# Order of the first stage: row statistics, weight scaling and loads of x moved between engines

## The diff under test

The loads of x for tile 1 are issued right behind those of tile 0; those of tiles 2 and on come from GpSimd's queue in two halves, and wait for GpSimd's and VectorE's reading of the buffer. The scaling of the second weight halves moves from GpSimd to VectorE. Statistics: for tiles 0 and 1 VectorE takes half the row blocks with bn_stats; the rest of `stat`, the inverse root by four Newton steps included (ScalarE's Sqrt and VectorE's reciprocal before), and all of `xn` move to GpSimd. Gates f and o have rings of 8 buffers up to chunk 40 (4 before, and from there on). Transposes and R of tile 1 stand ahead of chunk 4, the f products of chunks 4 to 7 ahead of their o products. For later tiles xr and xn are spread otherwise over the chunks, R of tile 7 follows chunk 44, the W1 loads start at chunk 48 (47 before), and the two small sort matmuls write a transpose bank.

```diff
-SUMS_FROM = {3: 11, 4: 16, 5: 22, 6: 28, 7: 34}
+SUMS_FROM = {3: 12, 4: 17, 5: 23, 6: 29, 7: 35}
-RT = SUMS_FROM[7] + 12
+RT = SUMS_FROM[7] + 9
-W1_AT = RT + 1
+W1_AT = RT + 4
+def ring(n):
+    return n % 8 if n < DEEP else n % 4          # DEEP = 40
...
# SyncE
-                store_xn(0)
-                sy.wait_ge(d_wi, 16)
-                load_x(1)
-                sy.wait_ge(d_wo[1], 16)
-                load_x(2)
+                for half in range(2):
+                    sy.dma_start(
+                        out=x_buf[1][:, 2 * half * D:2 * (half + 1) * D].rearrange("p (s d) -> p s d", s=2),
+                        in_=xin[TT + 256 * half:TT + 256 * (half + 1), :].rearrange("(s p) d -> p s d", p=128),
+                    ).then_inc(d_x1[half], 16)
+                sy.wait_ge(g_norm, 2)
...
# GpSimd
-                def scale_half(dst, landed):
-                    g.wait_ge(landed[1], 16)
-                    for k in range(KC):
-                        at = slice(k * D + TT, (k + 1) * D)
-                        g.tensor_scalar(dst[:, at], dst[:, at], norw_cm[:, k:k + 1], None, OP.mult)
-                    g.drain().then_inc(g_w, 1)
+                def stat(t):
+                    q, qi = stt[t % 2], stt_i[t % 2]
...
+                    g.tensor_scalar(qi[:, 0:8], qi[:, 20:28], -0.5, ROOT_SEED, OP.mult, OP.add)
+                    g.drain()
+                    for step in range(4):
+                        g.tensor_tensor(w, r, r, OP.mult)
+                        g.drain()
+                        g.tensor_tensor(w, w, q[:, 20:28], OP.mult)
+                        g.drain()
+                        g.tensor_scalar(w, w, -0.5, 1.5, OP.mult, OP.add)
+                        g.drain()
+                        g.tensor_tensor(r if step < 3 else q[:, 20:28], r, w, OP.mult)
+                        g.drain()
+                    g.drain().then_inc(g_stat, 1)
+                def make_xn(t, sub):
+                    q = stt[t % 2]
...
+                    g.tensor_scalar(xn[:, sub * D:(sub + 1) * D], x_buf[t % 2][:, sub * D:(sub + 1) * D],
+                                    q[:, 8 + sub:9 + sub], q[:, 20 + sub:21 + sub], OP.subtract, OP.mult)
+                def load_x(t, half):
+                    g.wait_ge(v_xr, t - 1)
+                    g.wait_ge(g_norm, 2 * (t - 2) + half + 1)
...
+                stat(0)
+                for sub in range(SUB):
+                    make_xn(0, sub)
+                for half in range(2):
+                    load_x(2, half)
                 for n in range(NT * KC):
                     fmax(n)
                     if n == EARLY - 1:
-                        g.wait_ge(d_cst, 32)
-                        scale_half(wfT, d_wf)
-                        scale_half(woT, d_wo)
+                        stat(1)
+                        make_xn(1, 0)
...
# TensorE
                 do_W()
+                for k in range(3):
+                    do_T(1, k)
                 do_R(0)
+                for k in range(3, 6):
+                    do_T(1, k)
                 do_V(0)
+                for k in range(6, KC):
+                    do_T(1, k)
+                heads(0)
+                heads(1)
+                do_R(1)
+                te.wait_ge(v_w, 3)
+                for q in range(EARLY, KC):
+                    proj(q, "f", wfT)
...
+                te.wait_ge(v_w, 4)
+                for q in range(EARLY, KC):
+                    proj(q, "o", woT)
+                    if q < KC - 1:
+                        heads(q)
...
# VectorE, before the loop of the chunks
+                moments(1)
+                make_xr(1)
...
+                for k in range(1, KC, 2):
+                    ev_T(1, k)
+                scale_half(wfT, d_wf, 1)
                 for n in range(NT * KC):
                     do_chunk(n)
+                    if n == 1:
+                        scale_half(woT, d_wo, 1)
```

More of the change, by code:

```diff
@@ L40 @@
 ROUND = 12582912.0
+ROOT_SEED = 1597463007.0
 XA, XL, XC, XB = 8, 4, 7, 4
@@ L60 @@
 RW = E + KC
-SUMS_FROM = {3: 11, 4: 16, 5: 22, 6: 28, 7: 34}
+DEEP = 40
+SUMS_FROM = {3: 12, 4: 17, 5: 23, 6: 29, 7: 35}
 PE_AT = {q: [] for q in range(NT * KC)}
[L63 to L70, removed]
+SUMS_AT = {7: [(2, 0), (2, 1)], 8: [(2, 2), (2, 3)]}
+STAT_AT, XR_AT, XN_AT = {9: 2}, {9: 2}, {10: (2, 0), 11: (2, 1), 12: (2, 2), 13: (2, 3)}
+for _q, _n in ((12, 2), (13, 2), (14, 4)):
+    for _k in range(_n):
+        PE_AT[_q].append(("T", 2, sum(len(PE_AT[q]) for q in (12, 13, 14))))
 PE_AT[15].append(("R", 2))
@@ L74 @@
         SUMS_AT.setdefault(_q + _i, []).append((_t, _i))
[L75 to L79, removed]
-RT = SUMS_FROM[7] + 12
+        if _t < 7:
+            PE_AT[_q + 7 + _i] += [("T", _t, 2 * _i), ("T", _t, 2 * _i + 1)]
+        elif _i < 2:
+            PE_AT[_q + 7 + _i] += [("T", _t, 4 * _i + k) for k in range(4)]
+        XN_AT[_q + 5 + _i] = (_t, _i)
+    STAT_AT[_q + 4], XR_AT[_q + 5] = _t, _t
+    PE_AT[_q + (11 if _t < 7 else 9)].append(("R", _t))
+RT = SUMS_FROM[7] + 9
 PE_AT[RT + 3].append(("S", 1))
-PE_AT[RT + 11].append(("S", 2))
+PE_AT[RT + 12].append(("S", 2))
 SORT_AT = {RT + 1: 1, RT + 4: 2, RT + 5: 3, RT + 6: 4, RT + 7: 5, RT + 8: 6, RT + 11: 7}
 REGS_AT = RT + 9
-GATHER_AT = RT + 13
-W1_AT = RT + 1
+GATHER_AT = RT + 14
+W1_AT = RT + 4
 BIAS_AT = {5: 0, 7: 1, 9: 2, 11: 3}
@@ L96, in counts @@
         tr["T", 0, k] = len(tr)
[L97 to L100, removed]
+    for first in (0, EARLY):
+        for which in ("f", "o"):
+            for q in range(first, first + EARLY):
+                pjn[which, q] = len(pjn)
+    for k in range(KC):
+        tr["T", 1, k] = len(tr)
+    vl["R", 1] = len(vl)
+    for q in range(KC, NT * KC):
         pjn["f", q] = len(pjn)
         pjn["o", q] = len(pjn)
-    for q in range(NT * KC):
-        if q >= KC and q % KC == 0:
+        if q % KC == 0:
             vl["V", q // KC] = len(vl)
         for what in PE_AT[q]:
-            if what[0] == "T":
+            if what[0] == "R":
+                vl[what] = len(vl)
+            else:
                 tr[what] = len(tr)
-            else:
-                vl[what] = len(vl)
     def rows(i):
@@ L132, in counts, with user_before @@
     return tr, vl, pjn
+def ring(n):
+    return n % 8 if n < DEEP else n % 4
+def user_before(n):
+    same = [m for m in range(n) if ring(m) == ring(n)]
+    return same[-1] if same else None
 def block_of(i):
@@ L213, in build_core @@
     stt = [cst("stt0", [128, 32], F32), cst("stt1", [128, 32], F32)]
+    stt_i = [s.bitcast(I32) for s in stt]
+    bnx = cst("bnx", [128, 24], F32)
     lg_all = cst("lg_all", [128, NB * E], F32)
@@ L244, in build_core @@
     oh_u = place("oh_u", [128, NB * 128], BF16, OFF_LO + 8 * KB)
-    f_sb = [place("f_sb%d" % i, [128, TT], F32, OFF_ST + 2 * KB * i) for i in range(4)]
-    o_sb = [place("o_sb%d" % i, [128, TT], F32, OFF_ST + 8 * KB + 2 * KB * i) for i in range(4)]
+    off_deep = [OFF_W1 + 28 * KB, OFF_W1 + 30 * KB, OFF_XT + 64 * KB, OFF_XT + 66 * KB,
+                OFF_XT + 68 * KB, OFF_XT + 70 * KB, OFF_XT + 72 * KB, OFF_ST + 24 * KB]
+    off_f = [OFF_ST + 2 * KB * i for i in range(4)] + off_deep[:4]
+    off_o = [OFF_ST + 8 * KB + 2 * KB * i for i in range(4)] + off_deep[4:]
+    f_sb = [place("f_sb%d" % i, [128, TT], F32, off_f[i]) for i in range(8)]
+    o_sb = [place("o_sb%d" % i, [128, TT], F32, off_o[i]) for i in range(8)]
     u_sb = [place("u_sb%d" % i, [128, TT], F32, OFF_ST + 16 * KB + 2 * KB * i) for i in range(2)]
@@ new lines, in make_xn @@
+                def make_xn(t, sub):
+                    q = stt[t % 2]
+                    if t == 1 and sub == 0:
+                        g.wait_ge(d_xn0, 16)
+                    elif t >= 2 and sub == 0:
+                        g.wait_ge(d_xn, 16 * (t - 1))
+                    g.tensor_scalar(xn[:, sub * D:(sub + 1) * D], x_buf[t % 2][:, sub * D:(sub + 1) * D],
+                                    q[:, 8 + sub:9 + sub], q[:, 20 + sub:21 + sub], OP.subtract, OP.mult)
+                    if sub % 2 == 1:
+                        g.drain().then_inc(g_norm, 1)
@@ new lines, in load_x, with store_xn @@
+                def load_x(t, half):
+                    g.wait_ge(v_xr, t - 1)
+                    g.wait_ge(g_norm, 2 * (t - 2) + half + 1)
+                    g.dma_start(
+                        out=x_buf[t % 2][:, 2 * half * D:2 * (half + 1) * D].rearrange("p (s d) -> p s d", s=2),
+                        in_=xin[t * TT + 256 * half:t * TT + 256 * (half + 1), :].rearrange("(s p) d -> p s d", p=128),
+                    ).then_inc(d_x[t % 2][half], 16)
+                def store_xn(t):
+                    g.wait_ge(g_norm, 2 * (t + 1))
+                    g.dma_start(
+                        out=xnr[t * TT:(t + 1) * TT, :].rearrange("(s p) d -> p s d", p=128),
+                        in_=xn[:, :].rearrange("p (s d) -> p s d", s=SUB),
+                    ).then_inc(d_xn, 16)
@@ L552, in _ @@
                     if n == EARLY - 1:
```

(150 more changed lines are left out.)

112 lines of the change are left out of this document (54 added, 58 removed).

## The computation

```python
xn = layernorm(x)                                  # eps 1e-5, rows of 1024
r = xn * rsqrt(mean(xn * xn) + 1e-6) * norm_w      # rmsnorm
f = max(sigmoid(r @ w_forget.T), 0.9)
v = r @ w_input.T                                  # summed over each head's 128 values
o = sigmoid(r @ w_output.T)
h = f * h + (1 - f) * v                            # scan along the sequence
s = xn + o * h.sum(-1)
idx = argmax(xn @ W_router)                        # 4 experts
g = gelu(xn @ W1[idx] + b1[idx]) @ Wo + bo + xn
out = x + s * silu(layer_norm(g))
```

## Where the time went without the edit

| what | us |
|---|---|
| device time, median of 3 runs | 1425.82 (1413.7 to 1434.35) |
| the profiled execution's own time | 1413.83 |
| its span, core 2 of 8 | 1412.3 |
| busy: PE / DVE / ACT / POOL | 1269.2 / 740.2 / 548.1 / 440.9 |
| PE busy in 0:20, 20:40, 40:60, 60:80, 80:100 | 0.00, 15.10, 9.01, 3.19, 10.08 |
| mean granted TensorE clock in the last three of them | 0.75, 0.50, 0.67 |

### Its profile

The page is one execution under the profiler, slowest core; times in us unless marked ns, Lnnn a source line. Parts: engine busy times, 40 slices in busy tenths (PEclk is TensorE's granted clock), DMA queues, the critical chain, the costliest instruction groups (busy, mean ns, idle before and its releaser), DMA issues.

```text
span 1412.3 us, 23233 instructions; the slowest of 8 cores (1395.1 to 1412.3 us)
## 1 busy us (share of the span) xinstructions
PE 1269.2 (90%) x6680; PEld 597.6 (42%) x6810; DVE 740.2 (52%) x1121; ACT 548.1 (39%) x889; POOL 440.9 (31%) x396
## 2 busy tenths in 40 slices
PE   2358979998858899999999999999899999999995
PEld 1213434443434454544444444544344444444442
DVE  4246778888633142403123140400398988987766
ACT  4327868742334433333333334330133333333322
POOL 2441111223352110010101010012477767666762
PEclk9769999999989999999999999999999999999998
DMA  9916657469773397968696876979947467476331
GB/s 169 194 45 146 146 146 187 123 126 181 145 172 91 113 180 146 150 147 140 164 189 116 162 139 142 155 214 251 279 134 253 151 216 245 134 238 232 130 115 60
DMA packets 129763, 228.36 MB, mean 162 GB/s; under 512 B 41776, under 2 KB 86960, under 8 KB 127600
## 3 DMA queue, kind: packets, MB, share of 16 engines
q0 software_dynamic: 36832, 107.76, 35.7%
q1 hardware_dynamic: 92816, 119.10, 32.5%
HBM read 199.58 MB, written 67.11 MB: 189 GB/s over the span
## 4 chain that ended last, share of the span: by engine, by line
PE 74%; DMA 7%; DVE 5%; issue 4%; ACT 3%; DVEq 2%; POOL 2%; another core or an unknown queue 1%; POOLq 1%; ACTq 0%; SPq 0%
PE bank L887 28%; PE bank L811 20%; PE bank L825 14%; PE bank L722 7%; DMA wo_sb<-wo 3%; PE bank L839 2%; ACT junk L932 2%; DVE s_sb L1117 1%; DMA x_a<-x 1%; DMA xg<-xnr,idx_s 1%; DMA x_b<-x 1%; PE bank L661 1%; PE bank L785 1%; POOLq L507 1%
## 5 line engine op out<-in xcount | busy, mean ns | idle before, releaser
L811 PE MATMUL bank<-xT,w 128*128 128x512 bf16 x1249 | 282.5, 381 | 8.6 <-ACT xT L998 7.0
L887 PE MATMUL bank<-wo_sb,itB 128*128 128x512 bf16 x1004 | 227.5, 382 | 5.5 <-DMA wo_sb<-wo 4.5
L825 PE MATMUL bank<-w,xs 128*128 x931 | 226.2, 381 | 2.7 <-issue 1.1
L887 PE MATMUL bank<-wo_sb,itA 128*128 128x512 bf16 x1003 | 224.5, 379 | 3.4 <-issue 1.9
L1411 DVE TENSOR_TENSOR hs<-bank,bias 128x512 f32<-128x512 f32 x120 | 83.0, 692 | 251.5 <-PE bank L825 235.7
L811 PEld LDWEIGHTS bank<-xT,w 128*128 x1280 | 124.6, 98 | 152.1 <-issue 9.8
L1006 ACT ACTIVATE st<-bank,b1sel 128x512 bf16<-128x512 f32 x160 | 109.9, 687 | 172.4 <-PE bank L811 169.3
L887 PEld LDWEIGHTS bank<-wo_sb,itB 128*128 128x128 bf16 x1024 | 100.8, 98 | 127.5 <-issue 8.4
L887 PEld LDWEIGHTS bank<-wo_sb,itA 128*128 128x128 bf16 x1024 | 100.1, 98 | 123.5 <-issue 3.2
L722 PE MATMUL bank<-xrT,wfT 128*128 128x512 bf16 x493 | 125.1, 398 | 26.2 <-POOLq L507 20.4
L722 PE MATMUL bank<-xrT,woT 128*128 128x512 bf16 x502 | 125.5, 394 | 16.1 <-POOLq L507 9.0
(11 more groups left out here) (191 smaller groups left out, 1363.1 us busy)
## 6 DMA issues: line engine op xcount, KB each, us to landing
w<-w POOLq DMA_DIRECT2D x64, 512.0 KB, 17.5
inter<-st SPq DMA_DIRECT2D x32, 640.0 KB, 7.6
itA<-inter SPq DMA_DIRECT2D x8, 2048.0 KB, 10.3
itB<-inter SPq DMA_DIRECT2D x7, 2048.0 KB, 18.0
inter<-st_s SPq DMA_DIRECT2D x24, 512.0 KB, 14.1
xnr<-xn SPq DMA_DIRECT2D x8, 1024.0 KB, 7.9
x_b<-x SPq DMA_DIRECT2D x4, 2048.0 KB, 14.2
ysr<-ytm SPq DMA_DIRECT2D x16, 512.0 KB, 5.1
```

The lines of the kernel that those rows point to most:

```text
L811: ins = te.matmul(bank[W1BANKS[n % NWB]][:, :], w1k[s % 2][k][:, bass.ds(v, 128)], xT[j][:, k * TT:(k + 1) * TT], start=(k == 0), stop=(k ...
L825: ins = te.matmul(bank[W1BANKS[n % NWB]][:, :], xs[i][:, k * 128:(k + 1) * 128], w1k[s % 2][k][:, bass.ds(v, ES)], start=(k == 0), stop=(k ...
L887: return te.matmul(bank[2 * (u % 4) + half][:, :], it[b][c // 16][:, (c % 16) * TT + (u % 4) * 128:(c % 16) * TT + (u % 4) * 128 + 128], w ...
```

## On the chip

Change in run time: +5.9%.

The changed kernel takes 1505.24 us (median of 4 runs, 1498.7 to 1620.86), the kernel before, timed beside it, 1421.99 us. The ratio is 1.0591, with a 95% interval of 1.0506 to 1.0676: slower, by 83 us between the medians. Disturbed executions (a die at a lower clock, such as the 1620.86) are in the medians but not in the ratios, and two of the four of experiment 4 (1525.32 and 1601.46) are left out there.

A forecast was written before the change was run, and what follows sets the result against it. TensorE was taken to be bounded by unscaled weights, then late x, then its own work. Gains of 24 + 14 = 38 us, kept by later stages, take 1425.8 to 1388 us, 8 times in 10 between 1370 and 1410.

The forecast's parts named there:

- The Newton chain (about 23 small operations, an estimated 5 us a tile) and xn stay off the path: First stage, GpSimd: the moved small operations, 5 us a tile, and xn would not delay the kernel.
- Weights usable earlier, and the work of tile 1 in the wait, 24 us by chunk 7: Stage start: weight halves usable some 10 us earlier, tile 1 work filling the wait 12 to 15; chunk 7 ends about 90.
- 14 us more between chunks 7 and 28, at 4.5 us a chunk: Chunks 7 to 28: x asked for earlier and eight gates bring 5.15 us a chunk to 4.5, saving 14 us.
- eight gates ride over the statistics: Chunks 7 to 28: eight gates would carry work over GpSimd's statistics, part of the 14 us saving.
- From chunk 28 on I expect nothing: Chunk 28 onward: TensorE is nearly full there, at 4.50 us a chunk to chunk 34, so no gain.
- The strongest way to no gain, GpSimd at 5 us a chunk and 1418 us: First stage: slow per-row operations, xn perhaps 13 us a tile, make GpSimd pace it; about 1418 us, 1430 with late x.

The follow-up runs named there:

- experiment 4: The changed kernel with both the statistics (two Newton steps instead of four) and xn on VectorE: 1393.36 and 1392.47 us, against 1419.07 for the kernel before.

## Afterwards

### Why the prediction was wrong

It forecast 1388 us and a gain of 38; the kernel took 1505 us against 1422. The main cause of the outcome is that the row statistics, now on GpSimd, hold drains, and that a drain of GpSimd waits for the transfers that GpSimd has issued. GpSimd stood 46.8 us at the first one, until the weights had landed, and 1.4 to 8.3 us at seven later ones, 92.3 us in all. With the same work on the same engine and semaphores in place of the drains in the statistics and behind xn (the normed rows for the second stage) the kernel took 1427.87 us, 1.0045 times the kernel before (1.0024 to 1.0066): 77 of the 83 us were the drains. With xn on VectorE, the same exchange in the statistics alone brought 71 us (1489.39 to 1418.47).

- **"The Newton chain (about 23 small operations, an estimated 5 us a tile) and xn stay off the path": this is the step that failed.** The small operations take 7.8 us a tile, not 5, and even without drains they cost something (25 us at most, see below). What was not in the sum at all, and cost most, is the wait at the drain behind the first two of them. xr (the normed rows that TensorE transposes), and with it all of TensorE's work, hangs on the statistics: xr of tile 0 started at 68.5 us instead of 17.5. Later, GpSimd needed some 40 us for six chunks: in the stretch of 192.5 to 233.0 us these were 16.1 of xn, 4.2 of clips, 2.3 of issues, 8.3 in the stop and 8 of small operations, and the chain of waits ran through it.
- **Weights usable earlier, and the work of tile 1 in the wait, 24 us by chunk 7: the mechanism showed once the drains were gone.** TensorE's wait for scaled weights fell from 29.5 us to 4.8, and with the drains gone, when its work again began before the weights were there, it was 4.8 us too. The weights landed at about 60 us even with x of tile 1 ahead of them, and at 63 before. What the scaling and the work of tile 1 are worth each was not measured apart. In the changed kernel GpSimd's clip of chunk 8 came at 145.3 us, 25.6 later than before; without the drains it came at 90.4, 29.3 earlier, where 24 had been forecast for the end of chunk 7. With the statistics and xn on VectorE it came at 88.3.
- **14 us more between chunks 7 and 28, at 4.5 us a chunk: the loads right, the pace not.** The loads of x left the chain, but chunks 8 to 28 took 142.7 us instead of 100.4. Even without drains they took 120.6 us, and GpSimd stayed full: between 200.0 and 235.2 us, six chunks, it waited 1.6 us for a gate. But its load is not all of it: with xn on VectorE too, and GpSimd waiting 191.7 us for gates in the first 500 us, they still took 117.1. Only with both the statistics and xn on VectorE did they take 94.3, which is 6 us less than before and not 14. The argument that eight gates ride over the statistics did not hold either: VectorE's scan needs the clip of its chunk, which stands behind the statistics on GpSimd, and TensorE writes the head sums of a chunk into two banks that VectorE's scan frees, so it gets no more than two chunks ahead. The waits of the changed kernel show both, 97.8 us of VectorE for clips and 44.7 of TensorE for VectorE.
- **"From chunk 28 on I expect nothing": wrong in the same way.** Chunks 28 to 40 took 76.1 us instead of 54.0, since statistics of later tiles run there. From chunk 46 on the loss did not grow, and later stages kept it.
- **The strongest way to no gain, GpSimd at 5 us a chunk and 1418 us, named the right engine.** It named the slow per-row operations (13 us a tile; they take 16.1) and not the waits. Removing only xn from GpSimd gave 1489.39 us, so xn was worth 16 us where the drains were worth 77; with the drains gone, taking xn away as well gave 9 more (1427.87 to 1418.47; the intervals of the two ratios, 1.0024 to 1.0066 and 0.9972 to 1.0034, overlap). What the prediction called the worst was close to what the kernel does without its drains. That operations on GpSimd are slower than on VectorE is also in the Trainium skill (GPSIMD Engine Reference, Elementwise), with a ratio of 1.96 for a tensor_tensor of 2048 elements; here the xn operation took 3.77 us at the least on GpSimd and 0.81 on VectorE, a measured ratio of 4.7 for this operation, and that decides.

That the rest of the change is a gain was seen with both the statistics and xn on VectorE: about 1393 us in two executions, against 1419. This is 26 of the 38 us that were forecast; its clip of chunk 28 came 37.5 us earlier than before, that of chunk 40 only 30.4. From there to the kernel with xn on VectorE but the statistics, free of drains, on GpSimd (1418) it is 25 us for the place of the statistics and two more Newton steps, which were not priced apart. That these 25 us are mostly the delay of the clips behind about 8 us of small operations is what the waits suggest (VectorE waits 54.6 us for clips there and 1.9 with both on VectorE); no run took that delay away alone.

### What to carry to other kernels

Before work moves to an engine that also issues DMAs, look at every drain in it. On GpSimd, small dependent operations can be ordered by a semaphore that each raises and the next one waits for, which here ran at the same 0.34 us a step and did not wait for transfers. An engine that is idle on average can still be a bad place for a latency-bound chain when other engines wait for its next short operation. And when a profile puts an idle time down to "issue", ask which instruction that the profile doesn't count as busy stands in the gap, and what was under way when it ended.

### What the runs showed of the hardware

- A drain of GpSimd waits for DMAs that GpSimd has issued, loads and stores: 46.80 us behind the weight loads, ended at 60.99 us when that queue's last bytes had moved at about 60.3; a drain of 45.9 us when another was put ahead of it; 35.67 us of idle time behind xn when the statistics were gone; none with semaphores. The last of the eight stops, 1.38 us, had a store of xn ahead of it and no load of x.
- It waits for GpSimd's own queue and not for SyncE's. The eight long drains of the changed kernel's statistics all ended 0.5 to 1.2 us behind the last packet of GpSimd's queue, and at the end of six of them 16 to 22 packets of SyncE's queue were under way. In the kernel before, the drain behind the first scaling ended with the scaling at 71.5 us, with 16 packets of SyncE's queue under way; its own queue had been empty since 63.3, as the scaling had waited for the weights. So the drains that were there before cost no wait of this kind.
- The 128x1024 tensor_scalar from f32 to bf16 with two per-row factors took 3.77 to 4.92 us on GpSimd and 0.81 in the median on VectorE, while the clip of 128x512 f32 with two constants took 0.63 us in the median on GpSimd.
